# A recurrent layer and an attention layer on one core: states summed in four column groups, mixes in two row groups, whole weight tiles, idle products and a new order in the prologue

## The chip, the core and the metric

The kernel runs on one core of a Trainium2 chip. The core has a tensor engine (TensorE; its matmuls are the rows PE of a profile, its weight loads PEld), a vector engine (VectorE, DVE), a scalar engine (ScalarE, ACT), GpSimd (POOL) and SyncE (SP), which here only issues DMAs. Each works through a queue of its own in order, and they meet by semaphores. The metric is the device time of one launch in microseconds (us), lower is better. TensorE's clock has two levels, 1.2 and 2.4 GHz; a profile gives the granted clock as a share of the upper one.

## The reference

Eight batches of 128 tokens with 256 channels go through two layers. The first is recurrent (32 heads of 8 channels), the second is attention over the same tokens with 16 heads of 64. All is float32.

```python
xn = _ln(x, ln1_w, ln1_b);  sx = _token_shift(xn, state[:, i1])
xxx = jnp.tanh((xn + sx * maa_x) @ maa_w1).reshape(b, l, 5, 1, EXTRA_MAA)
xxx = jnp.matmul(xxx, maa_w2).reshape(b, l, 5, E)
x5 = xn[:, :, None] + sx[:, :, None] * (maa_stack + xxx)
w = jnp.exp(-jnp.exp(time_decay + jnp.tanh(x5[:, :, 1] @ decay_w1) @ decay_w2))
...
def step(s, rkvw):
    a = k_t[:, :, :, None] * v_t[:, :, None, :]
    out = jnp.einsum('bhk,bhkd->bhd', r_t, u * a + s)
    return (a + w_t[:, :, :, None] * s, out)
...
x = x + att * g @ Wo.T
x = x + rr * (kk @ ffn_Wv.T)
```

The second layer projects q, k and v from x and the context, takes softmax over scores of 256 x 256 for 16 heads, projects back, adds x and normalises.

## The kernel before

**Stages.** A batch of the first layer is a list of named stages: ln1, xhat, xT (normalise and turn), mixin (product with maa_w1), mix0, mix1, mix2 (five products with maa_w2, two, two and one), dec1, dec2 (decay), kr, vg (key and receptance, value and gate), vr0 to vr3 and scan0 to scan3 (the recurrence), then red (the sum of receptance times states over 8 channels of a head), a group norm with hrstd, attT, wo, xhat2, x2T, kkrr, ffn, which ends in z, the input of the second layer. The second layer has eight pairs of heads p = 0 to 7: scores, exponentials, normalise (GpSimd), turn, attend, and project for the next pair's q and k. V00 to V11 are its values; Y', YT', yst', yn', OT' are its output for the batch before.

**Staging.** Three batches are in work at once. While the attention of batch b runs pair by pair, `step` puts the recurrent stages of batch b + 1 (from red on) and b + 2 (up to the scans) between its parts. SCHEDULE says in which slot p, and in which of its phases a, b and c, a stage stands; SLOTS says for each engine where a, b and c lie among scores, project, turn and attend. Every engine runs the same list, each with its part of a stage. A prologue runs first: BEFORE["pro0"] is the recurrent part of batch 0 and BEFORE["pro1"] that of batch 1 with the rest of batch 0. Then come the steps "first" (b = 0), "loop" (b = 1 to 5, a hardware loop), "pre" (b = 6), "last" (b = 7) and a tail.

**Banks.** The stages' products go to two PSUM banks, scr0 and scr1, in turn (`scratch_plan`). A product waits until the bank's last content was taken by VectorE or ScalarE.

**Idle products.** In the prologue, L1263 issues FILL[name] products of 128 x 128 with the identity ahead of a stage; nobody reads them.

**States.** L1095 takes 16 products per batch, in each of which a piece of kv (128 x 128) is the stationary operand and `select`, 128 columns of ones and zeros, the moving one; token rows come out. They wait for rs_s, the products of receptance and states that GpSimd makes (`receive`, L429), with two waits per tile of 128 channels.

**Mixes.** `w2a_sb` holds the weights of four mixes as four tiles of 128 rows, zero outside a mix's own 32 rows, so L1055 takes whole products; the fifth lies in `w2b_sb`, 32 rows. mixin has a whole product and one of 32 columns (L1043), dec1 one of 64 columns (L1060), dec2 one of 64 rows (L1065).

## Time and profile before

| | us |
|---|---|
| median of three runs | 595.93 (594.73 to 598.01) |
| the profiled execution | 596.38 |
| its span | 594.7 |
| TensorE busy | 563.5 (95%) |
| VectorE busy | 389.9 (66%) |
| ScalarE busy | 311.1 (52%) |
| GpSimd busy | 294.2 (49%) |
| mean granted clock | 0.971 |

A timeline row gives the start, the busy time, engine, source line, operation, tile written <- tiles read, shape and count. A float32 product shows as two rows of TensorE, called passes here. A pass's busy time overlaps the next one's, so what a stretch of passes costs is read from start to start.

### The profile page before, as it was taken

The page shows a single profiled execution, that of the slowest core. Times are in us where ns is not written, and L with a number is a line of the kernel's source. Part 1 is how long each engine was busy: PE and PEld are TensorE (multiplying, and loading weights), DVE is VectorE, ACT ScalarE, POOL GpSimd, SP SyncE. Part 2 cuts the span into 40 slices and gives each one's busy share as a digit, 9 for nine tenths or more (in the row PEclk, how much of TensorE's full clock was granted, in tenths as well). Part 3 has the DMA queues.
Part 4 walks back from the last instruction along what each step waited for, and adds up shares of the span by engine and source line. Part 5 has one row for each costly group of instructions (what it writes and reads, how often), then busy time and mean ns, then how long its engine had stood idle before and what let it go on. Part 6 is the DMA issues. An engine that isn't in the chain of part 4 may idle for free.

```text
span 594.7 us, 12503 instructions
## 1 busy us (share of the span) xinstructions
PE 563.5 (95%) x4384; PEld 470.7 (79%) x4384; DVE 389.9 (66%) x900; ACT 311.1 (52%) x980; POOL 294.2 (49%) x319
## 2 busy tenths in 40 slices
PE   8768589999999999999999999999999999999995
PEld 7757488888888788888887788888888788878763
DVE  4464877767668667777668767777668746644552
ACT  1412335763567535862567535863567537655661
POOL 3362276265635665264635665274635653532351
PEclk9966899999999999999999999999999999999998
DMA  6900000000000000001000000000000000000000
GB/s 237 420 17 1 7 4 1 2 7 13 2 1 2 28 0 0 0 0 26 0 0 0 26 0 0 0 0 26 0 0 0 18 1 1 2 11 1 1 10 9
DMA packets 5900, 13.00 MB, mean 22 GB/s; under 512 B 784, under 2 KB 4464, under 8 KB 5104
## 3 DMA queue, kind: packets, MB, share of 16 engines
q1 hardware_dynamic: 5872, 12.62, 5.8%
q8 instruction: 18, 0.29, 0.2%
q14 instruction: 10, 0.08, 0.0%
HBM read 11.57 MB, written 1.05 MB: 21 GB/s over the span
## 4 chain that ended last, share of the span: by engine, by line
PE 75%; POOL 10%; issue 6%; DVE 6%; ACT 2%; POOLq 0%; DVEq 0%; ACTq 0%
PE qk_ps L1129 9%; PE s_ps L1155 8%; PE qk_ps L1130 8%; PE o_ps L1180 7%; PE t_ps L1168 7%; PE scr L1143 6%; POOL prob L470 6%; PE scr L1095 5%; PE scr L1189 5%; PE scr L1023 5%; PE scr L1055 4%; PE scr L1016 3%; PE scr L1083 2%; POOL chain L429 2%; PE o_ps L1263 2%
## 5 line engine op out<-in xcount | busy, mean ns | idle before, releaser
L470 POOL TENSOR_TENSOR prob<-prob,rden 128x512 f32<-128x512 f32 x128 | 136.4, 1087 | 129.5 <-DVE rden L871 129.5
L599 ACT ACTIVATE prob<-s_ps,nmax 128x256 f32<-128x256 f32 x256 | 119.4, 477 | 77.1 <-DVE nmax L863 77.1
L863 DVE TENSOR_REDUCE nmax<-s_ps 128x2 f32<-128x512 f32 x128 | 82.4, 686 | 43.9 <-PE s_ps L1155 43.9
L1129 PE MATMUL qk_ps<-z_sb,wqk_sb 128*128 128x128 f32 x512 | 103.9, 285 | 0.3 <-DVE z_sb L850 0.3
L1130 PE MATMUL qk_ps<-u_sb,wqk_sb 128*128 128x128 f32 x512 | 99.8, 277 | 0.0
L1129 PEld LDWEIGHTS qk_ps<-z_sb,wqk_sb 128*128 128x128 f32 x512 | 78.5, 193 | 5.5 <-issue 0.6
L1130 PEld LDWEIGHTS qk_ps<-u_sb,wqk_sb 128*128 128x128 f32 x512 | 78.6, 194 | 0.0
L429 POOL TENSOR_TENSOR chain<-states,kr_sb 128x512 f32<-128x512 f32 x32 | 41.5, 1302 | 69.8 <-DVE states L778 69.8
L856 DVE SCALAR_TENSOR_TENSOR q_lo<-qk_ps,cst,q_hi 128x256 fp32r<-128x256 f32 x64 | 30.8, 481 | 67.1 <-ACT k_hi L592 67.0
L1168 PE MATMUL t_ps<-ident,prob 128*128 128x128 f32 x512 | 68.6, 274 | 3.2 <-POOL prob L470 3.2
L1180 PE MATMUL o_ps<-probT,v_sb 128*64 128x256 f32 x512 | 69.4, 392 | 0.0
L1168 PEld LDWEIGHTS t_ps<-ident,prob 128*128 128x128 f32 x512 | 57.5, 141 | 8.5 <-POOL prob L470 5.9
L591 ACT ACTIVATE q_hi<-qk_ps,cst 128x256 fp32r<-128x256 f32 x64 | 30.2, 472 | 54.9 <-PE qk_ps L1130 54.9
L452 POOL TENSOR_TENSOR hrstd<-hve,minus_half 128x32 f32<-128x32 f32 x8 | 43.6, 5452 | 23.5 <-DVE hve L806 23.5
L599 ACT ACTIVATION_READ_ACCUMULATOR prob<-s_ps,nmax 128x1 f32 x256 | 53.1, 207 | 0.0
L605 ACT ACTIVATE probT<-t_ps 128x512 f32<-128x512 f32 x64 | 38.9, 608 | 17.2 <-PE t_ps L1168 17.2
L1180 PEld LDWEIGHTS o_ps<-probT,v_sb 128*64 128x64 f32 x512 | 31.0, 136 | 21.0 <-issue 10.8
L867 DVE COPY probT<-t_ps 128x512 f32<-128x512 f32 x64 | 42.5, 664 | 6.1 <-PE t_ps L1168 6.1
L1155 PE MATMUL s_ps<-k_hi,q_hi 64*128 64x256 f32 x256 | 43.0, 330 | 0.7 <-DVE k_lo L858 0.7
L778 DVE TENSOR_TENSOR_SCAN states<-w_rep,chain 128x516 f32<-128x516 f32 x32 | 42.7, 1342 | 0.2
L612 ACT ACTIVATE attnT<-o_ps 128x256 f32<-128x256 f32 x64 | 25.4, 397 | 31.4 <-PE o_ps L1180 31.3
L1155 PEld LDWEIGHTS s_ps<-k_hi,q_hi 64*128 64x128 f32 x256 | 24.3, 184 | 20.5 <-issue 15.4
(141 smaller groups left out, 1082.2 us busy)
## 6 DMA issues: line engine op xcount, KB each, us to landing
l0w_sb<-in_l0w SPq DMA_DIRECT2D x2, 1024.0 KB, 6.1
wqk_sb<-in_wqkv SPq DMA_DIRECT2D x1, 2048.0 KB, 11.1
wqk_sb<-in_winj SPq DMA_DIRECT2D x1, 2048.0 KB, 16.7
x_sb<-in_x SPq DMA_DIRECT2D x8, 128.0 KB, 2.2
u_in<-in_ctx_in SPq DMA_DIRECT2D x8, 128.0 KB, 2.2
prob<-in_wqkv SPq DMA_DIRECT2D x1, 1024.0 KB, 19.0
probT<-in_winj SPq DMA_DIRECT2D x1, 1024.0 KB, 21.0
out_z<-o_sb SPq DMA_DIRECT2D x8, 128.0 KB, 1.7
```

What stands on the lines that cost most here:

```text
L429: pool.tensor_tensor(kv[:, n, :, :], states[:, t, d, 0:T], r, ALU.mult).then_inc(rs_s, 1)
L452: pool.tensor_tensor(hrstd[:, :], hve[:, :], minus_half[:, :], ALU.pow).then_inc(hrstd_s, 1)
L470: pool.tensor_tensor(x, x, r, ALU.mult).then_inc(norm_s, 1)
L599: last = act.activation(prob[:, par, h, it, :], s_ps[h][:, it, :], ACT.Exp, bias=nmax[:, par, h, it:it + 1], accum_out=prob_sum[:, par, h, ...
L778: dve.tensor_tensor_scan(states[:, t, d, :].rearrange("p d x -> p (d x)"), w_rep[:, t, :, :].rearrange("p d x -> p (d x)"), chain[:, n, :, ...
L863: dve.tensor_reduce(nmax[:, p % 2, h, :], s_ps[h][:, :, :], AX.X, ALU.max, negate=True).then_inc(max_s, 1)
L867: dve.tensor_copy(probT[:, p % 2, 1, :, :], t_ps[1][:, :, :]).then_inc(probT_s[1], 1)
L1129: pe.matmul(dst, wqk_sb[:, 0, lt, o], z_sb[:, lt * P:(lt + 1) * P], start=True, stop=False)
L1130: last = pe.matmul(dst, wqk_sb[:, 1, lt, o], u_sb[:, lt * P:(lt + 1) * P], start=False, stop=True)
L1155: last = pe.matmul(s_ps[h][:, it, :], q[rows, p % 2, it * P:(it + 1) * P], k[rows, p % 2, :], start=(i == 0), stop=(i == 2))
L1168: last = pe.transpose(t_ps[h][:, jt, it * P:(it + 1) * P], prob[:, p % 2, h, it, jt * P:(jt + 1) * P], ident[:, :])
L1180: last = pe.matmul(o_ps[h * DH:(h + 1) * DH, :], v1_sb[:, jt, p, h * DH:(h + 1) * DH], probT[:, p % 2, h, jt, :], start=(jt == 0), stop=(j ...
```

## The change

Six things change.

1. red: `head_ones` becomes the stationary operand, 32 columns of it at a time, and two pieces of kv (256 columns) the moving one. Four such products, g = 0 to 3, write 32 partitions each of one bank, and the two tiles t accumulate. ScalarE copies the sums to `yh`, and a new stage yh turns them into token rows (two transposes) and takes the two products with `bonus`; the group norm and GpSimd's hrstd move from red to yh. The waits for rs_s go from four to two.
2. mix0 and mix1 are issued together, product by product in turn, from row groups 0 and 2 (32 rows each) into their two banks. `w2_sb` holds the weights twice, shifted by 32 rows; the zeroed tile and VectorE's memset go.
3. mixin has two whole tiles (the columns of the second overlap those of the first), dec1 and dec2 are padded with zeros by GpSimd to whole tiles.
4. SCHEDULE and SLOTS put stages in other phases.
5. The prologue has another order: xhat of batch 1 ahead of red, hrstd ahead of mix0, the splits of the value weights (hi0, lo0, hi1, lo1) as stages of their own.
6. FILL is kept per section and also covers pro1: 53 idle products in pro0 and 68 in pro1, where there were 40, all in pro0.

```diff
+MIX_ROWS = {0: (0, 0), 1: (1, 0), 2: (0, 2), 3: (1, 2), 4: (1, 3)}
...
-SCHEDULE = {(0, 'start'): ['ln1', 'xhat', 'split', 'red'], (0, 'a'): ['xT'], (0, 'b'): ["Y'"], (0, 'c'): ['V00', 'mixin'], (1, 'a'): ['mix0', 'hrstd', 'mix1'], (1, 'b'): ['attT', 'V01'], (2, 'a'): ['wo', 'mix2'], (2, 'b'): ['xhat2'], (2, 'c'): ['dec1', "YT'"], (3, 'a'): ['dec2'], (3, 'b'): ['x2T'], (3, 'c'): ['kr', 'vg', 'V10'], (4, 'a'): ['vr0', 'scan0'], (4, 'b'): ['vr1'], (4, 'c'): ['vr2'], (5, 'a'): ['scan1', "yst'"], (5, 'b'): ["yn'"], (5, 'c'): ['V11'], (6, 'a'): ['scan2'], (7, 'a'): ['takex', 'kkrr', "OT'"], (7, 'b'): ['vr3'], (7, 'c'): ['scan3', 'ffn']}
+SCHEDULE = {(0, 'start'): ['ln1', 'xhat', 'split', 'red'], (0, 'a'): ['yh', 'xT'], (0, 'c'): ["Y'", 'V00', 'mixin'], (1, 'a'): ['hrstd', 'mix0', 'mix1'], (1, 'b'): ['attT', 'V01'], (2, 'a'): ['mix2'], (2, 'b'): ['dec1', "YT'"], (2, 'c'): ["yst'"], (3, 'a'): ['wo', 'xhat2'], (3, 'b'): ['dec2'], (3, 'c'): ['x2T', 'kr', 'vg', 'V10'], (4, 'a'): ['vr0', 'scan0'], (4, 'b'): ['vr1', 'vr2', "yn'"], (5, 'b'): ['V11'], (5, 'c'): ['scan1', 'scan2'], (6, 'a'): ['vr3'], (7, 'a'): ['scan3', 'kkrr'], (7, 'b'): ['takex'], (7, 'c'): ['ffn', "OT'"]}
...
-FILL = {'xT': 9, 'mixin': 10, 'mix0': 5, 'dec1': 4, 'dec2': 3, 'vr0': 4, 'vr1': 2, 'vr2': 3, 'red': 4}
+FILL = {('pro0', 'xT'): 8, ('pro0', 'mixin'): 11, ('pro0', 'mix0'): 4, ('pro0', 'dec1'): 4, ('pro0', 'dec2'): 3, ('pro0', 'vr1'): 2, ('pro0', 'vr2'): 4, ('pro1', 'red'): 8, ('pro0', 'xhat'): 2, ('pro1', 'ffn'): 2, ('pro1', 'vr0'): 5, ('pro1', 'vr3'): 5, ('pro0', 'scan1'): 4, ('pro1', 'mix2'): 5, ('pro1', 'ln1'): 3, ('pro1', 'lo0'): 5, ('pro1', 'hi1'): 5, ('pro1', 'scan1'): 6, ('pro0', 'vr0'): 2, ('pro1', 'mixin'): 2, ('pro0', 'scan3'): 2, ('pro1', 'mix1'): 4, ('pro1', 'takex'): 1, ('pro0', 'vr3'): 2, ('pro0', 'mix1'): 2, ('pro1', 'xT'): 11, ('pro1', 'scan3'): 3, ('pro1', 'x2T'): 1, ('pro0', 'scan2'): 3, ('pro1', 'yh'): 1, ('pro1', 'xhat2'): 1}
...
-SLOTS = {'pe': ['scores', 'a', 'project', 'turn', 'b', 'attend', 'c'], 'act': ['exp0', 'a', 'qk', 'exp1', 'b', 'turned', 'attended', 'c'], 'dve': ['max0', 'max1', 'a', 'qk', 'b', 'sums', 'turned', 'c'], 'pool': ['a', 'b', 'norm', 'c'], 'pe0': ['attend6', 'turn', 'project', 'start', 'attend7'], 'act0': ['turned', 'attend6', 'qk', 'start', 'attend7'], 'dve0': ['turned', 'qk', 'start']}
+SLOTS = {'pe': ['scores', 'a', 'project', 'turn', 'b', 'attend', 'c'], 'act': ['exp0', 'qk', 'exp1', 'a', 'b', 'turned', 'c', 'attended'], 'dve': ['max0', 'max1', 'a', 'qk', 'sums', 'b', 'turned', 'c'], 'pool': ['a', 'norm', 'c', 'b'], 'pe0': ['attend6', 'turn', 'project', 'start', 'attend7'], 'act0': ['turned', 'attend6', 'qk', 'start', 'attend7'], 'dve0': ['turned', 'qk', 'start']}
...
-        w2a_sb = sb("w2a_sb", [P, 4, E])
-        w2b_sb = sb("w2b_sb", [XM, E])
-        dw1_sb = sb("dw1_sb", [P, ET, XD])
-        dw2_sb = sb("dw2_sb", [XD, E])
+        w2_sb = sb("w2_sb", [P, 2, E])
+        dw1_sb = sb("dw1_sb", [P, ET, P])
+        dw2_sb = sb("dw2_sb", [P, E])
-        head_ones = sb("head_ones", [P, HT])
-        select = sb("select", [P, HT, 2 * SD])
+        head_ones = sb("head_ones", [P, 3 * HT])
-        xxx = sb("xxx", [P, T])
-        xxx4 = sb("xxx4", [XM, T])
+        xxx = sb("xxx", [P, 2, T])
+        dtanh = sb("dtanh", [P, T])[:, :]
+        yh = sb("yh", [P, 2, T])
...
-            sp.wait_ge(w2a_zeroed, 1)
-            for m in range(4):
-                rows = slice(m * XM, (m + 1) * XM)
-                sp.dma_start(w2a_sb[rows, m, :], maa_w2[rows, :]).then_inc(in_mix, 16)
-            sp.dma_start(w2b_sb[:, :], maa_w2[4 * XM:5 * XM, :]).then_inc(in_mix, 16)
-            sp.dma_start(dw1_sb[:, :, :], decay_w1).then_inc(in_l0a, 16)
-            sp.dma_start(dw2_sb[:, :], decay_w2).then_inc(in_l0a, 16)
+            for g in range(2):
+                sp.dma_start(w2_sb[:, g, :], maa_w2[g * XM:g * XM + P, :]).then_inc(in_mix, 16)
+            sp.dma_start(dw1_sb[:, :, 0:XD], decay_w1).then_inc(in_l0a, 16)
+            sp.dma_start(dw2_sb[0:XD, :], decay_w2).then_inc(in_l0a, 16)
             sp.dma_start(s0_all[:, :, :, :], state0).then_inc(in_state, 16)
...
-                if name == "red":
+                if name == "yh":
                     pool.wait_ge(gn_s, 7 * c + 7)
...
-                act.activation(xxx[:, :], ps[:, 0:T], ACT.Tanh)
-                act.activation(xxx4[:, :], ps[0:XM, T:2 * T], ACT.Tanh).then_inc(free, 1)
+                act.activation(xxx[:, :, :], ps[:, 0:2 * T].rearrange("p (g n) -> p g n", g=2), ACT.Tanh).then_inc(free, 1)
...
+            def summed_states(section, c):
+                ps, free = l0_scratch(section, c, "red")
+                act.activation(yh[:, :, :], ps[:, 0:2 * T].rearrange("p (d n) -> p d n", d=2), ACT.Copy).then_inc(free, 1)
...
-                ps, free = l0_scratch(section, c, "red")
+                ps, free = l0_scratch(section, c, "yh")
...
-                dve.tensor_tensor(att[:, :], ps[:, 0:E], tmp, ALU.add).then_inc(free, 1)
-                dve.wait_ge(free, at(section, "red", c)[2] + 1)
+                dve.tensor_tensor(y, ps[:, 0:E].rearrange("p (d h) -> p h d", d=SD), heads(tmp), ALU.add).then_inc(free, 1)
+                dve.wait_ge(free, at(section, "yh", c)[2] + 1)
...
+                    for g in range(2):
+                        for t in range(ET):
+                            last = pe.matmul(ps[:, g * T:(g + 1) * T], w1_sb[:, t, g * XM:g * XM + P], xin[:, t, :],
+                                             start=(t == 0), stop=(t == ET - 1))
+                elif name == "mix0":
+
+                    read(section, b, "mixin")
+                    banks = [scratch(section, b, used) for used in ("mix0", "mix1")]
+                    for k in range(2):
+                        for t in range(ET):
+                            for n in range(2):
+                                g, r = MIX_ROWS[MIX_ORDER[MIX_USES[n][1][k]]]
+                                rows = slice(r * XM, (r + 1) * XM)
+                                last = pe.matmul(banks[n][:, (k * ET + t) * T:(k * ET + t + 1) * T],
+                                                 w2_sb[rows, g, t * P:(t + 1) * P], xxx[rows, g, :], start=True, stop=True)
+                                if (k, t, n) == (1, ET - 1, 0):
+                                    last.then_inc(scr_ready, 1)
+                elif name == "mix2":
+                    ps = scratch(section, b, name)
+                    g, r = MIX_ROWS[MIX_ORDER[SLOT_G]]
+                    rows = slice(r * XM, (r + 1) * XM)
                     for t in range(ET):
-                        pe.matmul(ps[:, 0:T], w1_sb[:, t, 0:4 * XM], xin[:, t, :], start=(t == 0), stop=(t == ET - 1))
-                    for t in range(ET):
-                        last = pe.matmul(ps[0:XM, T:2 * T], w1_sb[:, t, 4 * XM:5 * XM], xin[:, t, :],
-                                         start=(t == 0), stop=(t == ET - 1))
-                elif name in ("mix0", "mix1", "mix2"):
-                    if name == "mix0":
-                        read(section, b, "mixin")
-                    slots = MIX_USES[int(name[3])][1]
-                    ps = scratch(section, b, name)
-                    for k, slot in enumerate(slots):
-                        m = MIX_ORDER[slot]
-                        for t in range(ET):
-                            w = w2a_sb[:, m, t * P:(t + 1) * P] if m < 4 else w2b_sb[:, t * P:(t + 1) * P]
-                            v = xxx[:, :] if m < 4 else xxx4[:, :]
-                            last = pe.matmul(ps[:, (k * ET + t) * T:(k * ET + t + 1) * T], w, v, start=True, stop=True)
+                        last = pe.matmul(ps[:, t * T:(t + 1) * T], w2_sb[rows, g, t * P:(t + 1) * P], xxx[rows, g, :],
+                                         start=True, stop=True)
                 elif name == "dec1":
                     pe.wait_ge(x5_s, 3 * c + 1)
                     ps = scratch(section, b, name)
                     for t in range(ET):
-                        last = pe.matmul(ps[0:XD, 0:T], dw1_sb[:, t, :], x5[:, SLOT_W, t, :], start=(t == 0), stop=(t == ET - 1))
+                        last = pe.matmul(ps[:, 0:T], dw1_sb[:, t, :], x5[:, SLOT_W, t, :], start=(t == 0), stop=(t == ET - 1))
...
+                    for t in range(ET):
+                        pe.wait_ge(rs_s, 4 * c + 2 * t + 2)
+                        for g in range(4):
+                            last = pe.matmul(ps[g * 2 * HT:(g + 1) * 2 * HT, 0:2 * T],
+                                             head_ones[:, (1 - t) * HT:(3 - t) * HT],
+                                             kv[:, 2 * t:2 * t + 2, g, :], start=(t == 0), stop=(t == ET - 1))
+                elif name == "yh":
                     pe.wait_ge(bonus_s, c + 1)
+                    read(section, b, "red")
+                    ps = scratch(section, b, name)
                     for t in range(ET):
-                        pe.matmul(ps[:, E + t * HT:E + (t + 1) * HT], bonus[:, t, :], head_ones[:, :], start=True, stop=True)
-                    for t in range(ET):
-                        for dh in range(2):
-                            n = 2 * t + dh
-                            pe.wait_ge(rs_s, 4 * c + n + 1)
-                            for d in range(dh * 4, dh * 4 + 4):
-                                last = pe.matmul(ps[:, t * P:(t + 1) * P], kv[:, n, d - dh * 4, :],
-                                                 select[:, :, SD - d:2 * SD - d], start=(d == 0), stop=(d == SD - 1))
+                        pe.matmul(ps[:, E + t * HT:E + (t + 1) * HT], bonus[:, t, :], head_ones[:, HT:2 * HT], start=True, stop=True)
+                    for d in range(2):
+                        last = pe.transpose(ps[:, d * P:(d + 1) * P], yh[:, d, :], ident[:, :])
...
+            def fill(section, name):
+
+                for _ in range(FILL.get((section, name), 0)):
+                    pe.matmul(o_ps[:, 0:P], ident[:, :], ident[:, :], start=True, stop=True)
+
             for name in BEFORE["pro0"]:
-                for _ in range(FILL.get(name, 0)):
-                    pe.matmul(o_ps[:, 0:P], ident[:, :], ident[:, :], start=True, stop=True)
+                fill("pro0", name)
                 if name == "mixin":
-                    pe.wait_ge(in_mix, 16 * 6)
+                    pe.wait_ge(in_mix, 16 * 3)
                 if name == "dec1":
                     pe.wait_ge(in_l0a, 16 * 3)
+                    pe.wait_ge(setup, SETUP_STEPS)
                 stage("pro0", -2, name)
             for name in BEFORE["pro1"]:
-                if name == "red":
-                    pe.wait_ge(setup, SETUP_STEPS)
+                fill("pro1", name)
                 if name == "wo":
                     pe.wait_ge(in_l0b, 16)
```

The order of TensorE at the start of the first step (the loop has the same with attend behind red): scores are s_ps, project is qk_ps, L1095 is red. Before, from the last product of project:

```order
L1130 MATMUL qk_ps<-u_sb,wqk_sb 128x128
L1089 MATMUL scr<-head_ones,bonus 128x16 x2
L1095 MATMUL scr<-select,chain 128x128 x16
L1155 MATMUL s_ps<-k_hi,q_hi 128x256 x2
L1155 MATMUL s_ps<-k_lo,q_hi 128x256 x2
L1155 MATMUL s_ps<-k_hi,q_lo 128x256 x2
L1155 MATMUL s_ps<-k_hi,q_hi 128x256 x2
L1155 MATMUL s_ps<-k_lo,q_hi 128x256 x2
L1155 MATMUL s_ps<-k_hi,q_lo 128x256 x2
L1029 MATMUL scr<-ident,xhat 128x128 x2
```

Now:

```order
L1139 MATMUL qk_ps<-u_sb,wqk_sb 128x128
L1095 MATMUL scr<-chain,head_ones 32x256 x8
L1164 MATMUL s_ps<-k_hi,q_hi 128x256 x2
L1164 MATMUL s_ps<-k_lo,q_hi 128x256 x2
L1164 MATMUL s_ps<-k_hi,q_lo 128x256 x2
L1164 MATMUL s_ps<-k_hi,q_hi 128x256 x2
L1164 MATMUL s_ps<-k_lo,q_hi 128x256 x2
L1164 MATMUL s_ps<-k_hi,q_lo 128x256 x2
L1103 MATMUL scr<-head_ones,bonus 128x16 x2
L1105 MATMUL scr<-ident,yh 128x128 x2
L1026 MATMUL scr<-ident,xhat 128x128 x2
```

Red went from 16 products of 128 columns to eight of 256 with 32 weight columns, the bonus products moved behind the scores, and two transposes of yh came in ahead of xhat's.

TensorE in the prologue from the last vr transposes (L1083, now L1088) to mixin (L1041, now L1039). Before:

```order
L1083 MATMUL scr<-ident,chain 128x128 x8
L1089 MATMUL scr<-head_ones,bonus 128x16 x2
L1095 MATMUL scr<-select,chain 128x128 x16
L1029 MATMUL scr<-ident,xhat 128x128 x2
L1041 MATMUL scr<-xin,w_sb 128x128 x2
L1043 MATMUL scr<-xin,w_sb 32x128 x2
L1055 MATMUL scr<-xxx,w2a_sb 128x128 x8
L1029 MATMUL scr<-ident,att 128x128 x2
```

Now:

```order
L1088 MATMUL scr<-ident,chain 128x128 x4
L1273 MATMUL o_ps<-ident 128x128 x16
L1095 MATMUL scr<-chain,head_ones 32x256 x8
L1273 MATMUL o_ps<-ident 128x128
L1103 MATMUL scr<-head_ones,bonus 128x16 x2
L1105 MATMUL scr<-ident,yh 128x128 x2
L1273 MATMUL o_ps<-ident 128x128 x11
L1026 MATMUL scr<-ident,xhat 128x128 x2
L1273 MATMUL o_ps<-ident 128x128 x2
L1039 MATMUL scr<-xin,w_sb 128x128 x4
L1273 MATMUL o_ps<-ident 128x128 x5
L1050 MATMUL scr<-xxx,w_sb 128x128 x8
```

Idle products (o_ps<-ident) now stand ahead of red, xT, mixin and the mixes, sixteen of them ahead of red.

VectorE in slots 5 and 6 of the first step: nmax are the two maxima of a slot, rden the end of its exponentials, chain<-scr a key times value, states a scan. Before, from slot 5's maxima on:

```order
L863 TENSOR_REDUCE nmax<-s_ps 128x2 x2
L778 SCALAR_TENSOR_TENSOR states<-w_rep,chain 128x516
L856 SCALAR_TENSOR_TENSOR q_lo<-qk_ps,cst,q_hi 128x256
L858 SCALAR_TENSOR_TENSOR k_lo<-qk_ps,k_hi 128x256
L871 RECIPROCAL rden<-prob_sum 128x4
L867 COPY probT<-t_ps 128x512
L863 TENSOR_REDUCE nmax<-s_ps 128x2 x2
L778 SCALAR_TENSOR_TENSOR states<-w_rep,chain 128x516
L856 SCALAR_TENSOR_TENSOR q_lo<-qk_ps,cst,q_hi 128x256
L858 SCALAR_TENSOR_TENSOR k_lo<-qk_ps,k_hi 128x256
```

Now, from slot 5's maxima on:

```order
L861 TENSOR_REDUCE nmax<-s_ps 128x2 x2
L854 SCALAR_TENSOR_TENSOR q_lo<-qk_ps,cst,q_hi 128x256
L856 SCALAR_TENSOR_TENSOR k_lo<-qk_ps,k_hi 128x256
L869 RECIPROCAL rden<-prob_sum 128x4
L865 COPY probT<-t_ps 128x512
L776 SCALAR_TENSOR_TENSOR states<-w_rep,chain 128x516 x2
L861 TENSOR_REDUCE nmax<-s_ps 128x2 x2
L764 TENSOR_TENSOR chain<-scr,kr_sb 128x4x128
L854 SCALAR_TENSOR_TENSOR q_lo<-qk_ps,cst,q_hi 128x256
L856 SCALAR_TENSOR_TENSOR k_lo<-qk_ps,k_hi 128x256
```

Scan1 and scan2 stood behind the maxima of slots 5 and 6; both now stand at the end of slot 5, ahead of slot 6's maxima.

## Rows read from the trace of the kernel before

**Rows 1.** The page: each engine's busy us, share, instructions; then one group of VectorE.

```profile
PE 563.5 (95%) x4384; PEld 470.7 (79%) x4384; DVE 389.9 (66%) x900; ACT 311.1 (52%) x980; POOL 294.2 (49%) x319
...
L863 DVE TENSOR_REDUCE nmax<-s_ps 128x2 f32<-128x512 f32 x128 | 82.4, 686 | 43.9 <-PE s_ps L1155 43.9
```

**Rows 2.** Windows: start:end, length, busy us (instructions) of PE, PEld, DVE, ACT, POOL; PEclk.

```profile
36.00:72.60 36.60, 23.12 (x107) 18.08 (x107) 23.94 (x50) 9.23 (x20) 12.62 (x11) 0.72 0.00 1
...
205.40:272.50 67.10, 66.86 (x540) 56.15 (x539) 48.09 (x112) 38.14 (x123) 36.44 (x39) 1.00 0.02 6
```

**Rows 3.** Timeline of ScalarE: start us, us, instruction; two batches, the same activation.

```profile
208.01 0.42 ACT L635 ACTIVATE zu_hi<-z_sb 128x256 fp32r<-128x256 f32 x1
...
275.13 0.42 ACT L635 ACTIVATE zu_hi<-z_sb 128x256 fp32r<-128x256 f32 x1
```

**Rows 4.** Timeline of TensorE in the loop; [idle before it <- what ended it].

```profile
211.37 1.08 PE L1180 MATMUL o_ps<-probT,v_sb 128*64 128x256 f32 x8
...
215.35 3.62 PE L1189 MATMUL scr<-attnT,wo_sb 128*128 128x256 f32 x16
...
220.19 0.61 PE L1041 MATMUL scr<-xin,w_sb 128*128 128x128 f32 x4
220.73 0.62 PE L1043 MATMUL scr<-xin,w_sb 128*32 128x128 f32 x4
221.29 0.39 PE L1155 MATMUL s_ps<-k_hi,q_hi 64*128 64x256 f32 x2
...
222.19 2.05 PE L1055 MATMUL scr<-xxx,w2a_sb 128*128 128x128 f32 x16
224.08 0.39 PE L1129 MATMUL qk_ps<-z_sb,wqk_sb 128*128 128x128 f32 x2
...
230.42 0.71 PE L1055 MATMUL scr<-xxx,w2b_sb 32*128 32x128 f32 x4
...
272.02 0.66 PE L1168 MATMUL t_ps<-ident,prob 128*128 128x128 f32 x4 [0.23 <-POOL prob L470]
...
274.30 0.52 PE L1089 MATMUL scr<-head_ones,bonus 128*128 128x16 f32 x4
```

**Rows 5.** Timeline of VectorE in the loop.

```profile
210.51 0.93 DVE L717 TENSOR_SCALAR xhat<-x_sb,mv,rstd 128x256 f32<-128x256 f32 x1 [0.92 <-POOL rstd L395]
211.48 0.42 DVE L794 TENSOR_TENSOR bonus_v<-v_sb,scr 128x256 f32<-128x256 f32 x1
...
214.29 0.18 DVE L806 TENSOR_SCALAR hve<-hsq 128x32 f32<-128x32 f32 x1
...
217.76 0.41 DVE L858 SCALAR_TENSOR_TENSOR k_lo<-qk_ps,k_hi 128x256 fp32r<-128x256 f32 x1
...
254.71 1.22 DVE L778 TENSOR_TENSOR_SCAN states<-w_rep,chain 128x516 f32<-128x516 f32 x1
```

**Rows 6.** Timeline of GpSimd in the loop.

```profile
214.55 5.45 POOL L452 TENSOR_TENSOR hrstd<-hve,minus_half 128x32 f32<-128x32 f32 x1 [2.52 <-DVE hve L806]
219.96 2.04 POOL L470 TENSOR_TENSOR prob<-prob,rden 128x512 f32<-128x512 f32 x2
```

**Rows 7.** Timeline of TensorE in the first step.

```profile
86.40 0.71 PE L1041 MATMUL scr<-xin,w_sb 128*128 128x128 f32 x4 [1.64 <-DVE xin L733]
```

**Rows 8.** The chain that ended last, in order of time, in the prologue.

```profile
29.86 6.19 PE scr L1095 x32
...
44.86 3.79 PE scr L1055 x16
...
48.68 1.14 DVE x L742 x4
...
53.93 3.73 PE scr L1023 x16
```

**Rows 9.** Timeline of GpSimd in the prologue.

```profile
30.86 3.17 POOL L429 TENSOR_TENSOR chain<-states,kr_sb 128x512 f32<-128x512 f32 x2 [1.17 <-DVE states L778]
...
39.15 5.53 POOL L452 TENSOR_TENSOR hrstd<-hve,minus_half 128x32 f32<-128x32 f32 x1 [4.18 <-DVE hve L806]
```

36 lines of the change are left out of this document (17 added, 19 removed).

## The prediction

> **What bounds the kernel now.** I read the busy shares first. TensorE is busy 95% of the span, VectorE comes next with 66% [rows 1]. A share over the whole span hides stages, so next the windows: in a loop batch TensorE works 66.86 of 67.10 us, while in the prologue (36 to 72.6 us) it works 23.12 of 36.60 us at a mean granted clock of 0.72 [rows 2]. These are two kernels with two limits. The loop is a TensorE stream with no gap: the same activation of ScalarE stands at 208.01 and 275.13, so a batch takes 67.12 us [rows 3], and whatever leaves TensorE's queue there leaves the time. The prologue is a chain through TensorE, VectorE, ScalarE and GpSimd, part of it at 1.2 GHz.
>
> The timeline of TensorE gives the prices [rows 4]. Every float32 product shows as two passes. Sixteen passes of 128 columns fill 222.19 to 224.08, 1.89 us: 0.112 each and about 0.1 for the first load. Sixteen of 256 columns take 3.62, about 0.22 each. The eight passes of attend, also of 256 columns, take only 1.08, where eight in a row would take 1.8: the two heads stand in two column groups and run side by side. Edges between weight shapes cost too: at 220.19 four whole passes take 0.54 up to the 32-column ones, which take 0.56 up to the scores, and four times 0.112 is 0.45. I price an edge (draining, and the load that nothing hides) at 0.1 to 0.2, 0.15 in the middle.
>
> **The change part by part, for one loop batch.**
> States: 32 passes of 128 columns go, 32 x 0.112 = 3.58. In come 16 passes of 256 columns in four groups of 32 columns; if four run side by side that is four waves, 4 x 0.22 = 0.88. Two transposes of yh add 4 x 0.112 = 0.45. That is -2.25. No row shows four groups at once. The bounds are four waves (0.88) and sixteen in a row (3.52); I take 0.88, since the nearest row, attend, shows no loss for two groups.
> Mixes: mix0 and mix1 were 16 x 0.112 = 1.79. Their products now alternate between row groups 0 and 2 and write two banks, as the scores do for their two heads; eight waves, 0.90: -0.9 (bound: nothing gained).
> Shapes: mixin, dec1 and dec2 as whole tiles keep their passes and lose their edges. Followed through one batch in the order of TensorE, shape changes fall from 33 to 30, though red, mix0 and mix2 bring edges of their own, since dec1, dec2, vr2 and V11 now stand inside whole-tile work: -0.45. The 32-row product mix2 (row at 230.42, with weights of a form of its own now as then) stays.
> A stall: before turn(7) TensorE waits for GpSimd's normalise (0.23 shown at 272.02, about 0.5 with its first half) [rows 4]. With scan3 out of the batch's last phase this goes: -0.4.
>
> The order puts some back. xhat ends 210.51 + 0.93 = 211.44 [rows 5], which is 6.05 us after the batch's first product (that one is 1.79 before the bonus product at 274.30 [rows 4], less 67.12: 205.39). TensorE now comes to xT earlier: project 1.79, red 0.88, attend 1.01, scores 0.90 (221.29 to 222.19), bonus and yh 0.9, edges 0.2, together 5.7. So xT waits: +0.35. The group norm (211.48 to 214.47, 3.0 us) now stands behind xhat and both maxima, and what follows it up to k_lo takes 218.17 - 214.47 = 3.7 with the maxima [rows 5]. So VectorE is through at 6.05 + 3.0 + 3.7 = 12.75, and adds Y' at 13.2 to 13.3. TensorE starts Y' at 8.2 (xT, then project), Y' and V00 take 220.19 - 215.35 = 4.84 [rows 4], and at 13.0 mixin wants the bank of Y': +0.2. hve is done at 6.05 + 1.2 (two maxima of 0.64 [rows 1]) + 3.0 = 10.3; GpSimd's power adds 5.45, its normalise 2.04 [rows 6]: 17.8. turn(0) stands at 13.2 + 1.0 (mixin) + 0.9 + 1.2 (mixes) + 1.8 = 18.1, so that wait is covered, by 0.3 only. VectorE takes scan1 and scan2 (1.22 us each [rows 5]) at the end of slot 5, ahead of slot 6's maxima. By my walk its queue is free 0.5 before the scores of slot 6, whose maxima can start 1.0 after them: 2.4 - 0.5 - 1.0 = 0.9 late, of which 0.1 reaches the scores of slot 7 through the exponentials: +0.1. ScalarE's new copy of red runs under attend and the scores, its one tanh replaces two, SyncE issues two w2 transfers for five and waits for no memset, GpSimd sets two pads to zero in place of select: none is on the path, and each is in the prologue or hidden by the 66.86 of TensorE's work [rows 2]. Adding it up: -2.25 - 0.9 - 0.45 - 0.4 + 0.65 = -3.35. Walking slot by slot with the same prices I get 63.5, so I take **-3.5 per batch**, a period of 63.6 us.
>
> Five loop batches give -17.5. The first step has no Y' to cover the longer chain on VectorE (it already waits 1.64 there for xin [rows 7]), so it gives -2.7; the step "pre" has red but no mixes, -2.4; the last step only two edges, -0.3. Steps together: **-22.9**.
>
> Prologue. Four things stand in it at half clock or in a row [rows 8]: red 6.19, the mixes 3.79, key and receptance 3.73. Red does not pay by itself: it waits for the last products of states and receptance on GpSimd, which end at 30.86 + 3.17 = 34.03 [rows 9]; then the last two waves, ScalarE's copy, yh: the group norm starts near 35.8, where it started at 36.1. What pays is what follows: xhat is done ahead of it, products at 2.4 GHz halve mixin and the mixes. That gain is capped: VectorE's queue has hrstd in front of mix0, and GpSimd's power ends at 39.15 + 5.53 = 44.68 [rows 9]. So mix1 ends about 45.1 + 2.2 = 47.3 where it ended 49.82 [rows 8], -2.5. Key and receptance at full clock: -1.9; the output product, value and gate, ffn products after them, at the lower clock in part: an estimate of -1.5; the end (scan1, wv_lo, z) keeps its length plus one product of 0.7 that now stands ahead of z. That is -5.2. The idle products cost nothing while a wait follows them, 0.22 each at full clock; but red's second half waits from about 30.2 to 34.0 with nothing behind it, and in this trace the clock fell after such holes, and then eleven idle products ahead of xT take about 4.7 us and eat part of the cover. Bounds: -1 (clock no better than now) to -8 (full clock all through); I take **-5.5**, since the power caps the gain either way.
>
> Span 594.7 - 22.9 - 5.5 = 566.3. The profiled execution took 596.38, 1.7 over its span, and stands 0.45 above the median 595.93. So 596.38 - 28.4 = 568.0; less those 0.45 and rounded, **567.5 us**.
>
> **The rivals.**
> (a) The four column groups overlap by pairs only, as attend does. Then red takes 1.76 instead of 0.88: +0.88 for each of the seven reds after the prologue, +6.2: 573.7. For it: the four read four moving streams at once and nothing shows more than two. Against: two cost nothing extra. 0.14. One after another would be 2.64 a batch, 586; 0.03.
> (b) Every wave of small tiles is longer by a third (streams share a port): 0.3 in red and 0.3 in the mixes, six or seven times, +3.9: 571.4. 0.12. The Trainium skill, TensorE: Matmul & The Clock Gate, Part 3: Packing small matmuls, gives 3.07 times for four row tiles and 2.38 times for three column tiles, not 4 and 3. By it red's 3.52 would become about 1.15, an estimate from that page.
> (c) VectorE becomes late: two scans in front of slot 6's maxima and the group norm behind slot 0's. If the scores then wait 1 us a batch and not the 0.1 I count, +0.9 x 6 = +5.4: 572.9. For it: the order; against: VectorE is busy 48.09 of 67.10 [rows 2] and can catch up. 0.12.
> (d) The prologue stays at half clock: +4.5: 572. 0.08.
> (e) Slower: small tiles cannot load the next weights while the array works, so each pass pays its load, as a first pass does now (0.1). Red: 16 x 0.32 + 0.45 = 5.6 against 3.58; mixes: 16 x 0.21 = 3.4 against 1.79; with the other terms +3.2 a batch, +21 over the steps, less the prologue: 612. It decides from the point where red and mixes together cost 4 us a batch more than I count; here they cost 6.7 more. Against it: attend and the scores, small tiles too, show no such gap. 0.02.
>
> **How the numbers follow.** My forecast, 563 to 571, gets 0.49; (a) 0.14 and 0.03, (b) 0.12, (c) 0.12, (d) 0.08, (e) 0.02. The range 560 to 577 takes in (a) by pairs, (b), (c), (d) and, below, full clock all through the prologue (565) with the new stalls absent (0.65 x 6 less, 561). A measurement of this kernel tells about 0.5%, 3 us. Only (e) and part of a total failure to overlap with new stalls come near no change: faster 0.96, same 0.02, slower 0.02.
>
> **What would show it.** Period between ScalarE's splits of z: 63.6, not 67.12. Red's sixteen passes: near 1 us from first to last, four starts a few ns apart; in (a) 1.8, in (b) 1.2. Mixes: eight pairs of starts 0.11 apart, 1.2 us up to project. mixin with no edge inside. A wait of TensorE at xT and at mixin in slot 0, none of more than 0.2 at the scores of slots 6 and 7; in (c) there. The first project at about 67 us, not 72.6, with hrstd's wait on VectorE at 44.7; in (d) at 71. I am wrong if red is long, if the clock after 34 us stays low, or if VectorE's queue sets the pace.

## The result and the profile after

The changed kernel takes 589.66 us (median of 4 runs, 589.58 to 590.28), the kernel before in the same comparison 595.41: ratio 0.990, 95% interval 0.987 to 0.993. It is faster by 1.0%, where 567.5 us was forecast, and it lies outside the range. In the profiled executions the span went from 594.7 to 587.9 us, -6.8 where the prediction had -28.4: about a quarter.

The page after, summary and slices, beside [rows 1]:

```profile
PE 550.4 (94%) x4434; PEld 459.1 (78%) x4434; DVE 407.6 (69%) x899; ACT 312.5 (53%) x980; POOL 305.1 (52%) x319
...
PEclk9979979999999899999999899999999899999999
...
PE 61%; DVE 16%; ACT 12%; issue 6%; POOL 4%; POOLq 0%; DVEq 0%; ACTq 0%
...
L776 DVE TENSOR_TENSOR_SCAN states<-w_rep,chain 128x516 f32<-128x516 f32 x32 | 47.8, 1517 | 0.3
```

TensorE is busy 13 us less than in [rows 1], yet the span gave only 6.8. ScalarE now has 12% of the chain that ended last (2% before). The granted clock dips once in every second batch, and a scan takes 1517 ns in the mean, where one in [rows 5] took 1.22 us.

Windows of three loop batches after (columns as in [rows 2]):

```profile
204.30:270.60 66.30, 63.23 (x532) 52.47 (x524) 50.75 (x113) 38.20 (x123) 38.61 (x38) 1.00 0.02 6
270.60:337.80 67.20, 64.72 (x532) 53.83 (x524) 50.25 (x113) 38.24 (x123) 37.48 (x38) 0.97 0.02 6
337.80:404.10 66.30, 63.25 (x532) 52.50 (x524) 50.73 (x112) 38.20 (x123) 38.60 (x38) 1.00 0.02 6
```

In a batch at full clock TensorE works 63.23 us where it worked 66.86 [rows 2]: the 3.6 us that were to go are gone. What came back is idle time, 3.07 us of a batch of 66.3; before it was 0.24. Every second batch takes 67.2, with 1.5 us more of work at a lower clock. The whole span, stretch by stretch, bounded by the first instruction of ScalarE's split (zu_hi):

| stretch | before | after | change | forecast |
|---|---|---|---|---|
| to the first split | 76.94 | 71.11 | -5.8 | -5.5 |
| first step | 63.96 | 65.92 | +2.0 | -2.7 |
| five loop batches | 335.6 | 334.3 | -1.3 | -17.5 |
| step "pre" | 56.65 | 55.66 | -1.0 | -2.4 |
| last step and tail | 61.6 | 60.9 | -0.6 | -0.3 |

The first step became longer. It has 6.8 us at half clock, from 73.8 on, where the first step before has none; in this window of nine us the mean is 0.62:

```profile
73.00:82.00 9.00, 8.87 (x51) 7.96 (x52) 6.99 (x17) 2.75 (x10) 4.45 (x7) 0.62 0.01 2
```

The operations came out as priced. TensorE after, the answers to [rows 4]:

```profile
203.58 1.07 PE L1095 MATMUL scr<-chain,head_ones 128*32 128x256 f32 x16
204.58 1.08 PE L1189 MATMUL o_ps<-probT,v_sb 128*64 128x256 f32 x8
...
214.84 1.14 PE L1039 MATMUL scr<-xin,w_sb 128*128 128x128 f32 x8
...
216.82 1.16 PE L1050 MATMUL scr<-xxx,w_sb 32*128 32x128 f32 x16
...
252.08 0.38 PE L1164 MATMUL s_ps<-k_hi,q_hi 64*128 64x256 f32 x2
...
256.23 1.08 PE L1189 MATMUL o_ps<-probT,v_sb 128*64 128x256 f32 x8
259.36 0.39 PE L1164 MATMUL s_ps<-k_hi,q_hi 64*128 64x256 f32 x2 [2.05 <-ACT prob L597]
...
264.76 1.13 PE L1013 MATMUL scr<-l0w_sb,ksq 128*128 128x256 f32 x4 [0.58 <-DVE ksq L835]
```

Sixteen passes of red in four column groups last 1.07 us, as attend's eight in two groups do, and the two mixes 1.16. But TensorE stands for 2.05 us ahead of the scores of slot 7, where nothing above 0.2 was expected. VectorE and GpSimd in the same place:

```profile
251.89 0.66 DVE L865 COPY probT<-t_ps 128x512 f32<-128x512 f32 x1
252.47 3.63 DVE L776 TENSOR_TENSOR_SCAN states<-w_rep,chain 128x516 f32<-128x516 f32 x2
256.03 1.26 DVE L861 TENSOR_REDUCE nmax<-s_ps 128x2 f32<-128x512 f32 x2
```

```profile
252.06 2.96 POOL L465 TENSOR_TENSOR prob<-prob,rden 128x512 f32<-128x512 f32 x2 [4.18 <-DVE rden L869]
254.98 3.25 POOL L424 TENSOR_TENSOR chain<-states,kr_sb 128x512 f32<-128x512 f32 x2
```

The scores of slot 6 start at 252.08, and their maxima could start 1.0 later, as they do elsewhere (the maxima of slot 7 at 260.37, 1.01 behind 259.36). They start at 256.03, behind scan1 and scan2, 2.95 us late ("late" here and below is counted from 1.0 us behind the scores). The two scans take 3.63 us, not 2.44.

The rest of a forecast loop batch is made of small things: 0.44 at xT (forecast 0.35), nothing at mixin (0.2), and 0.58 at the ffn product for ksq in every second batch, not forecast.

### The profile page after: what moved, and what is told of

Same layout as the page of the kernel before. It is cut to its first block, busy times and chain, and to the rows that moved or that the text cites. A ratio compares the mean times of both kernels' runs of the same rounds, so it can differ in the third digit from the quotient of the medians.

```text
span 587.9 us, 12648 instructions
## 1 busy us (share of the span) xinstructions
PE 550.4 (94%) x4434; PEld 459.1 (78%) x4434; DVE 407.6 (69%) x899; ACT 312.5 (53%) x980; POOL 305.1 (52%) x319
## 4 chain that ended last, share of the span: by engine, by line
PE 61%; DVE 16%; ACT 12%; issue 6%; POOL 4%; POOLq 0%; DVEq 0%; ACTq 0%
PE qk_ps L1138 7%; PE s_ps L1164 6%; PE qk_ps L1139 6%; ACT prob L597 6%; PE t_ps L1177 6%; PE o_ps L1189 6%; PE scr L1020 5%; PE scr L1013 5%; PE scr L1152 4%; PE scr L1198 4%; DVE states L776 4%; PE o_ps L1273 3%; DVE nmax L861 2%; POOL hrstd L447 2%; ACT chain L566 2%
## 5 line engine op out<-in xcount | busy, mean ns | idle before, releaser
L465 POOL TENSOR_TENSOR prob<-prob,rden 128x512 f32<-128x512 f32 x128 | 138.5, 1104 | 100.2 <-DVE rden L869 100.2
L424 POOL TENSOR_TENSOR chain<-states,kr_sb 128x512 f32<-128x512 f32 x32 | 45.6, 1437 | 69.6 <-DVE states L776 69.6
L865 DVE COPY probT<-t_ps 128x512 f32<-128x512 f32 x64 | 42.7, 668 | 15.6 <-DMA out_z<-o_sb 11.8
L1189 PEld LDWEIGHTS o_ps<-probT,v_sb 128*64 128x64 f32 x512 | 31.0, 136 | 23.0 <-issue 12.7
L776 DVE TENSOR_TENSOR_SCAN states<-w_rep,chain 128x516 f32<-128x516 f32 x32 | 47.8, 1517 | 0.3
L1273 PE MATMUL o_ps<-ident 128*128 128x128 f32 x242 | 35.4, 301 | 2.1 <-POOL ident L499 2.1
```

What stands on the lines that cost most here:

```text
L424: pool.tensor_tensor(kv[:, n, :, :], states[:, t, d, 0:T], r, ALU.mult).then_inc(rs_s, 1)
L465: pool.tensor_tensor(x, x, r, ALU.mult).then_inc(norm_s, 1)
L776: dve.tensor_tensor_scan(states[:, t, d, :].rearrange("p d x -> p (d x)"), w_rep[:, t, :, :].rearrange("p d x -> p (d x)"), chain[:, n, :, ...
L1189: last = pe.matmul(o_ps[h * DH:(h + 1) * DH, :], v1_sb[:, jt, p, h * DH:(h + 1) * DH], probT[:, p % 2, h, jt, :], start=(jt == 0), stop=(j ...
L1273: pe.matmul(o_ps[:, 0:P], ident[:, :], ident[:, :], start=True, stop=True)
```

## The experiments

Each change is to one table of the order, unless a line of code is shown. The kernel before ran at 595.4 to 596.1 us beside them. Theory A: the pair of scans ahead of slot 6's maxima took the gain. Its rivals are B, VectorE's wait for the store of the output at the end of a batch (in the profile after this is the largest idle time named at VectorE's copy of probT, 2.46 us in a batch), and C, that the scans are slow wherever they stand.

### The scans apart

```diff
-(5, 'b'): ['V11'], (5, 'c'): ['scan1', 'scan2'], (6, 'a'): ['vr3']
+(5, 'a'): ['scan1'], (5, 'b'): ['V11'], (6, 'a'): ['scan2', 'vr3']
```

> The kernel after, with one thing changed in the table of the order: scan1 back in (5,'a') and scan2 back in (6,'a'), each behind the maxima of its slot, where the changed kernel has both in (5,'c') ahead of the maxima of slot 6. Theory A (the pair of scans costs the gain): in the trace of after the pair takes 3.63 us at 252.47, the maxima of slot 6 start at 256.03, and TensorE waits 2.05 us at the scores of slot 7 for the exponentials. That wait should go to under 0.3 in each of six batches, and with it the stretch of about 3.4 us at granted clock 0.5 to 0.6 that follows it in every second batch (about 0.9 us a time, three times). 6 x 2.0 + 3 x 0.9 = 14.7: time 575, from 572 to 579. Theory B (the output's transposition in (7,'c') makes VectorE wait 2.46 us for the store's DMA before the last copy of the batch): nothing changes, 588 to 591. Theory C (the scans are slow because of GpSimd wherever they stand): a scan of 1.8 us remains in each place and 1 us of the wait moves elsewhere, 581.

Measured: 576.12 us, ratio to before 0.966 (0.963 to 0.970), 13.5 us less than the changed kernel. Windows of a batch, then VectorE at its slots 6 and 7:

```profile
199.00:263.30 64.30, 63.13 (x532) 52.46 (x524) 50.13 (x113) 38.22 (x123) 35.83 (x38) 1.00 0.02 6
```

```profile
247.76 1.29 DVE L861 TENSOR_REDUCE nmax<-s_ps 128x2 f32<-128x512 f32 x2 [0.54 <-PE s_ps L1164]
248.97 1.22 DVE L776 TENSOR_TENSOR_SCAN states<-w_rep,chain 128x516 f32<-128x516 f32 x1
...
252.93 1.29 DVE L861 TENSOR_REDUCE nmax<-s_ps 128x2 f32<-128x512 f32 x2 [0.35 <-PE s_ps L1164]
```

VectorE now waits for TensorE at the maxima, and no longer the other way round. In this execution every batch takes 64.31 us, at granted clock 1.00: the alternation went with the wait. Theory A holds. It is also the fastest of the four executions, 1.5 us under their median, at a mean granted clock of 0.995 where the other three have 0.983 to 0.986. No trace shows where those lose it. The kernel with one scan (below) has such a mean, 0.984, and its trace has 6.8 us at half clock from 34.2 us and 6.8 from 75.2, and none in the loop.

Of C a part is left. The last scan of a batch, at 254.14, takes 1.65 us, and TensorE does not wait for it. But the product behind it on VectorE, ksq, starts with a product of GpSimd at 255.87 and takes 1.44 us, and TensorE waits 0.73 us for it at ffn:

```profile
255.90 1.44 DVE L835 TENSOR_TENSOR ksq<-ksq 128x256 f32<-128x256 f32 x1
```

In the kernel before, where GpSimd is idle at that place, ksq takes 0.43 in every batch.

### The output early

```diff
-(7, 'a'): ['scan3', 'kkrr'], (7, 'b'): ['takex'], (7, 'c'): ['ffn', "OT'"]
+(7, 'a'): ['scan3', 'kkrr', "OT'"], (7, 'b'): ['takex'], (7, 'c'): ['ffn']
```

> The kernel after, with only OT' (the transposition of the output, its copy and so its store) moved from (7,'c') back to (7,'a'). Theory B (VectorE's wait of 2.46 us for the store at the end of the loop holds the next batch back): the wait goes and the time falls by up to 5 x 2 us, to 580. Theory A (the pair of scans): TensorE had no idle time behind that wait in the trace of after (attend(7) and scores(0) follow one another at 270.86 and 271.88), so nothing is gained: 588 to 591, with the wait of 2.0 us at the scores of slot 7 unchanged.

Measured: 588.99 us, ratio 0.988 (0.985 to 0.992), 0.7 us less than the changed kernel, which can't be told from nothing. VectorE's wait for the store is gone, the wait of 2.04 us at the scores of slot 7 stands. Theory B falls: an idle time of 11.8 us on the page was beside the path.

### The kernel before, with the scans paired

```diff
-(5, 'a'): ['scan1', "yst'"], (5, 'b'): ["yn'"], (5, 'c'): ['V11'], (6, 'a'): ['scan2']
+(5, 'a'): ["yst'"], (5, 'b'): ["yn'"], (5, 'c'): ['V11', 'scan1', 'scan2']
```

> The kernel before, with only scan1 and scan2 moved to (5,'c'), as the changed kernel has them. Theory A: the maxima of slot 6 start some 3 us late, and TensorE gets a wait of 1.5 to 2.2 us at the scores of slot 7 in six or seven batches: 595.4 + 6 x 2 = 607, from 603 to 611. Theory B and any theory that the loss needs the faster TensorE work of the new kernel: within 1.5 us of before, 594 to 597.

Measured: 605.61 us, ratio 1.015 (1.012 to 1.019), +9.7, inside 603 to 611. The pair takes 3.64 us here too, and TensorE waits 1.35 us at the scores of slot 7:

```profile
271.60 0.39 PE L1155 MATMUL s_ps<-k_hi,q_hi 64*128 64x256 f32 x2 [1.35 <-ACT prob L599]
```

So the loss needs none of the new work; the place of the scans makes it. It is smaller here: the scores of slot 6 start at 265.40 and their maxima at 268.27, 1.87 us late.

### The new work in the old order

The tables SCHEDULE and SLOTS of the kernel before in the changed kernel, with one name put in:

```diff
-(0, 'a'): ['xT'],
+(0, 'a'): ['yh', 'xT'],
```

> The kernel after with the order of the kernel before in its loop (the table of the schedule and of the slots, with the new stage yh put in at (0,'a')): the four column groups, the row groups, the whole tiles and the new prologue stay. If the prices of the operations are right and only the order lost them, a loop period is 67.1 - 2.25 - 0.9 - 0.45 = 63.5 to 64.0 without a wait above 0.6 us, and with the prologue's 5.8 us the time is 569 to 573. If the new operations cost more than priced, or VectorE is late for their sake whatever the order, the period stays near 66 and the time is 583 to 590.

Measured: 579.36 us, ratio 0.971 (0.968 to 0.975), a period of 64.78. The time lies between the two forecasts, 6 us above the one and 4 below the other. The forecast period of 63.5 to 64.0 was too low by 1: with waits of 0.6 us (xT 0.4, turn 0.2) TensorE's work is 64.2 in this order and 63.2 in the new one. So the new order as such is worth something (which of its edges and stalls make it up was not taken apart), and it beats the old one by 3.2 us once the scans are out of the way.

### One scan of the two

```diff
-(5, 'b'): ['V11'], (5, 'c'): ['scan1', 'scan2']
+(5, 'a'): ['scan1'], (5, 'b'): ['V11'], (5, 'c'): ['scan2']
```

> The kernel after with one of the two scans moved: scan1 in (5,'a'), scan2 left in (5,'c') ahead of the maxima of slot 6. It asks from which delay on the maxima count. With both scans there the maxima of slot 6 start at 256.03 and TensorE waits 2.05 us. One scan that runs beside GpSimd's division takes 1.7 to 2.0 us, so the maxima start 1.7 to 1.9 us earlier. Theory 'the wait is the delay less a fixed cover' (3.6 us late gave 2.05, so the cover is about 1.5): one scan leaves a wait of 0 to 0.4 us, and the time is 576 to 578.5, near that with both scans moved. Theory 'each scan costs its whole length': 1.0 to 1.2 us of wait remains in each of six batches, 582 to 584.

Measured: 576.80 us, ratio 0.967 (0.965 to 0.970). The one scan takes 1.78 us, the maxima of slot 6 start 1.1 us late, and 0.19 us of wait is left:

```profile
249.01 1.78 DVE L776 TENSOR_TENSOR_SCAN states<-w_rep,chain 128x516 f32<-128x516 f32 x1
250.71 1.26 DVE L861 TENSOR_REDUCE nmax<-s_ps 128x2 f32<-128x512 f32 x2
```

The first theory holds: delay less a fixed cover. With the next run there are three points:

| kernel | scores of slot 6 | their maxima | late (less 1.0) | wait at slot 7 | late - wait |
|---|---|---|---|---|---|
| one scan | 248.62 | 250.71 | 1.09 | 0.19 | 0.90 |
| short division | 249.07 | 251.71 | 1.64 | 0.73 | 0.91 |
| the changed kernel | 252.08 | 256.03 | 2.95 | 2.05 | 0.90 |

The cover is 0.9 us, less than the 1.5 that I expected. The first 0.9 us of delay cost nothing, each further us costs one. The cover belongs to this order of the engines: in the kernel before with the scans paired it is 1.87 less 1.35, 0.5 us.

### The division of slot 5 shortened

```diff
                 for h in range(2):
                     x = prob[:, p % 2, h, :, :]
                     r = rden[:, p % 2, h, :].rearrange("p (i o) -> p i o", o=1).to_broadcast([P, ET, E])
+                    if p == 5:
+                        x, r = x[:, :, 0:8], r[:, :, 0:8]
                     pool.tensor_tensor(x, x, r, ALU.mult).then_inc(norm_s, 1)
```

> The kernel after (both scans in (5,'c')), with GpSimd's division of the probabilities of slot 5 shortened to 8 of 256 columns in each row block, so its output is not the reference's; the instruction and its semaphores stay, it only lasts far less. That division (two of 1.48 us) runs in the trace of after beside the two scans (3.63 us together), where a scan alone takes 1.22 us and a division alone 1.02 us. Theory F (VectorE's scan and GpSimd's arithmetic slow each other when they run at once): the pair of scans falls to about 2.5 us as far as no other work of GpSimd starts beside it, the maxima of slot 6 start 0.5 to 1.2 us earlier, and TensorE's wait at the scores of slot 7 falls from 2.05 to 0.9 to 1.5 us: 589.7 - 6 x 0.9 = 584, from 580 to 586. Theory G (the second scan of a pair is slow by itself, or for a cause on VectorE alone): the pair stays at 3.6 us, and the time at 589 to 591.

Measured: 579.72 us, ratio 0.971 (0.968 to 0.975), a few tenths below the expected range, and the wait is below its range too. With the two scans still in (5,'c'):

```profile
249.44 2.35 DVE L778 TENSOR_TENSOR_SCAN states<-w_rep,chain 128x516 f32<-128x516 f32 x2
251.71 1.26 DVE L863 TENSOR_REDUCE nmax<-s_ps 128x2 f32<-128x512 f32 x2
```

The pair falls from 3.63 to 2.35 us, and the wait from 2.05 to 0.73. Theory F holds, G falls. Some 10 of the 13.5 us that the scans apart win come back with it, through the wait and through the clock, which stays at 1.00 in the loop here; what else a shorter division frees is in that number too.

How it adds them is seen in the changed kernel, in the view of one line and of one tile in 251 to 256 and 251 to 258 us (duration of the shortest, middle, longest):

```profile
L465 POOL TENSOR_TENSOR prob<-prob,rden x2: 1042/1504/1965, 252.1 to 253.1; 128x512 f32<-128x512 f32 x2
...
L776 DVE TENSOR_TENSOR_SCAN states<-w_rep,chain x2: 1714/1856/1998, 252.5 to 254.1; 128x516 f32<-128x516 f32 x2
L424 POOL TENSOR_TENSOR chain<-states,kr_sb x2: 1182/1642/2102, 255.0 to 257.0; 128x512 f32<-128x512 f32 x2
```

The first division starts at 252.06 and lasts 1.04; the first scan starts at 252.47 and lasts 1.71; the second division starts when the first ends and lasts 1.97, the second scan then 2.00, and GpSimd's next product 2.10. Each end lies 0.8 to 1.1 us behind the end before it, on the other engine: 253.10, 254.18, 255.02, 256.11, 257.08. They take turns, one whole instruction at a time, and each shows its own length plus the rest of the other's, to within 0.2 us. This agrees with the Trainium skill, SBUF — State Buffer, section "SBUF: two separate sides": the port pair that VectorE and GpSimd share is "an exclusive lock, not a bandwidth split", taken for a whole instruction, by a VectorE operation with two inputs in SBUF too. The maxima, which read PSUM, are not longer beside GpSimd: a pair takes 1.26 us beside its product at 256.03, and 1.27 at 248.48 with nothing beside it.

### Two swaps in slot 7

```diff
-(7, 'a'): ['scan3', 'kkrr'], (7, 'b'): ['takex'], (7, 'c'): ['ffn', "OT'"]
+(7, 'a'): ['kkrr', 'scan3'], (7, 'b'): ['takex'], (7, 'c'): ["OT'", 'ffn']
```

> The kernel with the scans apart (576.1) and two swaps in slot 7: kkrr ahead of scan3 in (7,'a'), and OT' ahead of ffn in (7,'c'). In the trace of the kernel with the scans apart TensorE still waits 0.7 us in each of six batches for VectorE's ksq, which stands behind scan3 (1.2 us) and behind ScalarE's four exponentials of slot 7. If scan3 on VectorE is what makes ksq late: the wait falls by 0.5 us or more and the 0.3 us of OT' covers the rest, 6 x 0.7 = 4 us, 572. If ScalarE's exponentials are (ksq is squared by ScalarE only behind them): only the 0.3 us of OT' is won, 574; and a later scan3 may be late for red in the next batch, which would make it 577.

Measured: 581.32 us, ratio 0.977 (0.973 to 0.980), 5.2 us more than the kernel with the scans apart, worse than any case expected. The wait at ffn went, but not because scan3 had held ksq: VectorE gets ksq from ScalarE 3.97 us behind the scores of slot 7, as with the scans apart (3.98), and beside an idle GpSimd it takes 0.42 us instead of 1.44. The price is behind it: scan3 stands behind ksq, and GpSimd waits for scan3 with the division of slot 7 behind.

```profile
259.01 0.42 DVE L835 TENSOR_TENSOR ksq<-ksq 128x256 f32<-128x256 f32 x1 [1.67 <-ACT ksq L581]
259.35 1.23 DVE L776 TENSOR_TENSOR_SCAN states<-w_rep,chain 128x516 f32<-128x516 f32 x1
```

```profile
260.66 1.19 POOL L424 TENSOR_TENSOR chain<-states,kr_sb 128x512 f32<-128x512 f32 x1 [2.84 <-DVE states L776]
261.80 2.22 POOL L465 TENSOR_TENSOR prob<-prob,rden 128x512 f32<-128x512 f32 x2
```

TensorE then waits 1.0 us at turn(7) for that division. I had named red of the next batch as the one that a late scan3 would hold; it was turn(7).

### Only the output ahead of ffn

```diff
-(7, 'c'): ['ffn', "OT'"]
+(7, 'c'): ["OT'", 'ffn']
```

in the kernel with the scans apart.

> The kernel with the scans apart (576.1) with OT' ahead of ffn in (7,'c'), and nothing else. TensorE does the two transpositions of OT' (0.31 us) inside the wait of 0.7 us for ksq, and not behind it: 6 x 0.3 = 1.8 us, 574.3, and a wait of 0.4 us left. The earlier run that also put kkrr ahead of scan3 lost 5 us; if it was OT' ahead of ffn that lost them (the copy of OT' and the wait for its store stand on VectorE ahead of z), this one is at 580 too; if it was scan3 behind the wait for ksq, with GpSimd's division of slot 7 behind its product, this one is at 574.

Measured: 574.51 us (6 runs, 573.89 to 575.34), ratio 0.964 (0.961 to 0.966). The wait at ffn falls from 0.73 to 0.36 us, the period from 64.31 to 64.1. It is the fastest version that ran: 3.6% below the kernel before and 15.2 us below the changed one. Its interval overlaps with that of the scans apart, and between executions of like clock (0.993 against 0.995, 0.984 and 0.985 against 0.983 to 0.986) it gains 0.7 and 1.0 us, which fits 0.2 us a batch. The swap of OT' was innocent in the run above.

### The prologue without idle products, and in the old order

Both start from the kernel with the scans apart. The first leaves out the 68 products of pro1 in FILL. The second has this order:

```diff
-'pro1': ['ln1', 'xhat', 'red', 'yh', 'hi0', 'xT', 'mixin', 'lo0', 'hrstd', 'mix0', 'mix1', ...
+'pro1': ['ln1', 'red', 'hi0', 'yh', 'xhat', 'xT', 'lo0', 'mixin', 'mix0', 'hrstd', 'mix1', ...
```

(and kkrr and ffn where the kernel before has them).

> The kernel with the scans apart (576.1) without the 68 idle products of the second part of the prologue (they compute nothing that is used; the output stays the same). The prologue became 5.8 us shorter in the changed kernel (first batch's split at 71.11, before 76.94). Theory D (the idle products hold TensorE's clock at its upper level, and half of the gain is theirs): without them granted clock of 0.5 appears between 30 and 70 us and the first project comes 2 to 4 us later, 578 to 580. Theory E (the new order alone made the gain, and the chain through GpSimd's power of 5.5 us and VectorE sets the length): less than 1 us, 575.5 to 577.

> The kernel with the scans apart (576.1) with the second part of the prologue in the order of the kernel before (red ahead of xhat, hrstd behind mix0, kkrr and ffn where they were), the idle products kept by name of their step. Theory E (order made the gain): the first split comes 3 to 5 us later, 579 to 581. Theory D (idle products made it): under 1.5 us, 576 to 577.5. The loop's period of 64.31 us must not change in either.

Measured: without idle products 579.03 us, ratio 0.971 (0.968 to 0.974), +2.9; in the old order 577.68, ratio 0.970 (0.967 to 0.974), +1.6, whose interval overlaps with that of the scans apart. Windows up to the first split, of the kernel with the scans apart and then without idle products:

```profile
36.00:70.60 34.60, 30.75 (x242) 27.97 (x241) 27.69 (x52) 10.06 (x22) 15.38 (x12) 0.97 0.02 5
```

```profile
36.00:74.27 38.27, 24.25 (x133) 19.79 (x132) 27.39 (x52) 10.65 (x22) 15.93 (x12) 0.72 0.01 4
```

The granted clock is 0.97 with them and 0.72 without, the level of [rows 2]. Theory D holds for the idle products: they are worth 2.9 us. The old order costs 1.6 by the medians, between the two theories, and it showed a fault in how I measured the prologue. In the old order the first split comes even earlier, at 70.16, but the second comes at 137.59, where the scans apart have 134.71. The first red then waits:

```profile
74.29 0.95 PE L1095 MATMUL scr<-chain,head_ones 128*32 128x256 f32 x8 [4.29 <-POOL chain L424]
```

The prologue ends not with the first projection but with GpSimd's last product of states. Not all of the 2.9 us between the second splits is the order's: this execution has half clock from 74.5 to 81.3, and the profiled one of the scans apart has not.

## Why the prediction was wrong

**The cause of the miss is a rival's mechanism, (c), priced at 5.4 us where it took 13.5 by the medians.** It had "If the scores then wait 1 us a batch and not the 0.1 I count, +0.9 x 6". The step that failed is the sentence on scan1 and scan2: "2.4 - 0.5 - 1.0 = 0.9 late, of which 0.1 reaches the scores of slot 7". Its three terms against the trace:
- "2.4": the pair takes 3.6. I took 1.22 us from a scan that ran while GpSimd was idle, and put the pair where GpSimd divides. +1.2. The rows shown ahead of the prediction hold only the undisturbed scan; the question which engine works beside the new place was not asked.
- "its queue is free 0.5 before the scores of slot 6": it is free at 252.47, 0.4 behind their start at 252.08. +0.9. The rows show the same cause once more, though no run takes it apart: yn', moved to slot 4, stands ahead of slot 5's maxima and beside GpSimd's division, and its two instructions take 1.70 us, where they take 0.60 beside an idle GpSimd in the kernel before. That is 1.1 us on the way to this queue. After, then before:

```profile
246.26 1.70 DVE L895 TENSOR_SCALAR y_sb<-y_sb,mv,rstd 128x128 f32<-128x128 f32 x2
```

```profile
258.18 0.60 DVE L897 TENSOR_SCALAR y_sb<-y_sb,mv,rstd 128x128 f32<-128x128 f32 x2 [0.83 <-POOL rstd L395]
```

- "of which 0.1 reaches": the cover of 0.8 was right; it is 0.9.

0.9 + 1.2 + 0.9 = 3.0 late, measured 2.95; less the cover 2.05. What was said against (c), that VectorE is busy 48.09 of 67.10 us and can catch up, is a share of a whole batch and says nothing of one slot. The rest of (c), the group norm behind slot 0's maxima, showed nothing: xT waits 0.44, for xhat as forecast.

**The clock was in no term of the loop.** In every second batch the hole of 2.05 us is followed by a stretch at half clock:

```profile
322.00:326.40 4.40, 2.36 (x26) 1.60 (x24) 3.75 (x8) 3.34 (x12) 3.04 (x3) 1.00 0.00 0
326.40:329.80 3.40, 3.40 (x15) 2.91 (x14) 2.81 (x3) 1.93 (x8) 2.23 (x4) 0.50 0.00 0
```

That stretch is at 1.2 GHz. 67.2 against 66.3 us is its price, 0.9 a time and three times in the loop; part of it stands in the time in which the other batches wait for ksq. Why every second batch and not every one is open: with the output early it was the third and the fourth of the five.

Where the 21.6 us went: in the spans of the profiled executions, the scans apart give back 15.0 (587.9 - 572.9). 12.7 of it are in the five loop batches, where the rows of the changed kernel have 5 x 2.05 of waits and 3 x 0.9 of clock, 12.9. 1.8 are in the first step and 0.5 ahead of it, and these are in good part not the scans: in its first step the changed kernel waits only 0.9 at the scores of slot 7, but has the 6.8 us at half clock, and this execution of the scans apart has none after 37.9 us. The medians, 13.5 apart, hold less of that luck. The 6.6 left over, by the batches of the kernel with the scans apart (first step 64.08, loop 64.31, "pre" 55.67):
- First step, 2.8 less than forecast. Red was priced as work of 3.58 us that becomes 0.88. But in the first step it stands behind GpSimd's last product of the prologue, and it waits 2.19 us there, a saving on TensorE that ends in a wait:

```profile
72.65 0.64 PE L1095 MATMUL scr<-chain,head_ones 128*32 128x256 f32 x8 [2.19 <-POOL chain L424]
```

  A further 0.6 is the wait for ksq.
- Loop, 0.7 in each of five batches: the wait for ksq, which is behind the four exponentials of slot 7 and takes 1.44 us beside GpSimd where it took 0.43. With 0.43 it would be done 1.0 earlier, more than the wait of 0.73: an estimate from these rows. The forecast had no term for it.
- "pre", 1.4: two waits of 0.5 for the division at turn and one of 0.4 at scores. With less work of other stages between its slots, TensorE is not the bound in all of this step, and taking 2.4 us from it gave 1.0.
- Against these, the prologue and the last step gave 1.1 more than forecast.

**What was right.** Red 1.07 us for a forecast near 1, the mixes 1.16 for 1.2, mixin without an edge: (a), (b) and (e) are out. From its first start to attend's red takes 1.00 us, less than the 1.15 of the estimate in (b). TensorE's work per batch fell by 3.6 to 3.7 us, and the sum had 2.25 + 0.9 + 0.45 = 3.6 for it. That the total fits is in part luck: in the old order the new work takes 2.8 off (66.86 to 64.04), less than the 3.15 counted for states and mixes alone, and the new order takes off another 0.9, where 0.45 was counted for all changes of shape. xT's wait was 0.44 for 0.35. The prologue up to the first split gave 5.8 for 5.5, and at a granted clock of 0.95 (d) is out; up to the first project, the mark that the prediction named, it gave 4.2 (68.36 after 72.61, "about 67" forecast). And the argument behind it (the order pays, capped by the power) is only in part borne out, since the runs give the idle products the larger share. Where the sum failed is on the side of the other engines.

## What to carry to other kernels

When an operation is moved, look up what the other engines do at its new place, and take its duration from a row where the same two run side by side: a scan of 1.22 us took 1.7 to 2.0 beside GpSimd's division, and ksq 1.44 for 0.43 beside its product. Where TensorE's work shrinks in a stream that is 99% full, write a second list of due times for each producer between its slots, since little cover is left between them: here 0.9 us, in the old order 0.5, and then one for one. And a saving in front of a wait for another engine, as in the first step, is none.

## What was not expected of the hardware

- VectorE's scans and GpSimd's products of two SBUF operands took turns: five ends in a row 0.8 to 1.1 us apart, over two engines. Against their length, short instructions lost more: ksq took 1.30 to 1.44 us for 0.43, the longer of yn' 1.13 for 0.35. Which of them suffers goes by who comes first: with the division shortened the scans take 1.22 and 1.21 us, and GpSimd's product beside the second one takes 2.02 instead of 1.18.
- Four column groups of 32 columns side by side cost the same as two of 64: 1.07 us for sixteen passes, 1.08 for eight, each of 256 columns.
- The granted clock fell to 0.50 for about 3.4 us behind a hole of 2.05 us in every second batch, and not behind the same hole in the batches between; with a hole of 1.35 us (the kernel before with the scans paired), 0.73 (short division) or less in each batch it stayed at 1.00 in the loop.
